# Attention scores of a head pair on separate 64-row halves of the array, issued in turn

## The edit

Queries are copied once, unpadded, into `q_full`. The scores of the units 2m and 2m+1 are issued together: for each half of the query tokens first the head in rows 0 to 63, then the head in rows 64 to 127, each into its own bank, eight instructions in a row. One signal is given per pair. The pairs are issued in slots 0, 2, 6, 10, 14, 18, 22 and 28; before, the units were issued in slots 0, 1, 2, 4, 6, ..., 28. A pair waits for both of its banks. The order of banks is unchanged, and so is everything else in the slots.

```diff
 def scores_at(s):
-    return s if s < 2 else unit_at(s, -2)
+    return {0: 0, 28: 7}.get(s, (s + 2) // 4 if s % 4 == 2 and s < 26 else None)
...
-            q_only = [[sb(f"q_only{j}{r}", [P, NT]) for r in range(4)] for j in range(2)]
+            q_full = [sb(f"q_full{r}", [P, NT]) for r in range(4)]
...
-            def pe_scores(pe, body, u, count):
-                p, b, j = head_of(u)
-                wait(pe, relu_done, count(z_before(u) + 1, UNITS))
+            def pe_scores(pe, body, m, count):
+                p, b, _ = head_of(2 * m)
+                wait(pe, relu_done, count(max(z_before(2 * m), z_before(2 * m + 1)) + 1, UNITS))
...
                 for c in range(2):
                     q0 = b * TP + c * IC
-                    last = nc.tensor.matmul(z[Z_BANK[u]][0:NI[c], c * TP:(c + 1) * TP], q_only[j][p][:, q0:q0 + NI[c]],
-                                            k_full[p][:, b * TP:(b + 1) * TP], start=True, stop=True)
+                    for j in range(2):
+                        rows = slice(j * DH, (j + 1) * DH)
+                        last = nc.tensor.matmul(z[Z_BANK[2 * m + j]][0:NI[c], c * TP:(c + 1) * TP], q_full[p][rows, q0:q0 + NI[c]],
+                                                k_full[p][rows, b * TP:(b + 1) * TP], start=True, stop=True)
                 last.then_inc(z_done, 1)
...
-                        for j in range(2):
-                            rows = slice(j * DH, (j + 1) * DH)
-                            last = nc.scalar.activation(q_only[j][arg][rows, :], sh[rows, 0:NT], ACT.Copy, scale=DH ** -0.5)
-                        last.then_inc(free, 1)
+                        nc.scalar.activation(q_full[arg][:], sh[:, 0:NT], ACT.Copy, scale=DH ** -0.5).then_inc(free, 1)
...
-                dve.wait_ge(z_done, count(u + 1, UNITS))
+                dve.wait_ge(z_done, count(u // 2 + 1, UNITS // 2))
...
-                    for r in range(4):
-                        nc.vector.memset(q_only[0][r][DH:P, :], 0.0)
-                        nc.vector.memset(q_only[1][r][0:DH, :], 0.0)
```

## The computation

```python
q, k, v = (to_heads(t) for t in jnp.split(layernorm(h) @ W_qkv, 3, axis=-1))   # 8 heads of 64
sim = jnp.einsum('bhid,bhjd->bhij', q, k) * 64 ** -0.5
out = jnp.einsum('bhij,bhjd->bhid', sparsemax(sim), v)      # sparsemax: relu(sim - tau), tau per row
h = h + merge_heads(out) @ W_out + b_out
h = h + shared_experts(layernorm(h)) + routed_top2_experts(layernorm(h))
```

## Where the time went without the edit

| | before |
|---|---|
| runs | 3138.05 us median (3135.6 to 3144.44) |
| profiled execution | 3134.94 us, span 3133.1 us, mean granted clock 0.97 |
| TensorE / VectorE / ScalarE busy | 2930.2 (94%) / 1933.5 (62%) / 1640.6 (52%) us |
| chain that ended last | TensorE 69%, VectorE 6%, ScalarE 5%, issue 4% |
| TensorE lines in that chain | values L811 12%, scores L775 11%, v L745 7%, transposes L797 6% |
| stretch 300 to 2600 us (attention) | TensorE busy 2166.24, VectorE 1694.93, ScalarE 1292.37 of 2300 us |

### Its profile

One profiled execution on the slowest core, in us unless ns is written; L12 is line 12 of the kernel. 1 busy time (PEld: TensorE's weight loads), 2 busy tenths in 40 slices (PEclk: granted clock), 3 DMA queues, 4 the chain that ended last, 5 costly groups with the idle time before them and its releaser, 6 DMA issues.

```text
span 3133.1 us, 52665 instructions
## 1 busy us (share of the span) xinstructions
PE 2930.2 (94%) x14052; PEld 2183.5 (70%) x14052; DVE 1933.5 (62%) x7302; ACT 1640.6 (52%) x3235; POOL 872.6 (28%) x768
## 2 busy tenths in 40 slices
PE   7999799999999999999999999999999996999997
PEld 5888567677777676777776767777676664677775
DVE  3221577777777777777777777777777752233332
ACT  2210355556555555565555555655655553555554
POOL 0000111111122111111221111112211124787887
PEclk9999899999999999999999999999999998999998
DMA  5331400000000000000000000000000007899997
GB/s 168 138 107 65 159 20 17 24 16 16 16 18 21 16 19 22 16 16 16 19 20 16 22 19 16 16 16 20 19 16 25 13 14 194 208 217 217 212 217 151
DMA packets 145336, 200.23 MB, mean 64 GB/s; under 512 B 45808, under 2 KB 120944, under 8 KB 145136
## 3 DMA queue, kind: packets, MB, share of 16 engines
q1 hardware_dynamic: 80960, 164.06, 17.0%
q0 software_dynamic: 62592, 34.19, 7.8%
q10 hardware_dynamic: 1584, 0.15, 0.0%
HBM read 140.27 MB, written 59.94 MB: 64 GB/s over the span
## 4 chain that ended last, share of the span: by engine, by line
PE 69%; DVE 6%; ACT 5%; issue 4%; DMA 3%; DVEq 1%; SPq 1%; POOL 1%; ACTq 0%; POOLq 0%
PE bank L811 12%; PE bank L775 11%; PE bank L745 7%; PE bank L797 6%; PE bank L786 5%; PE bank L720 5%; PE bank L1377 5%; PE bank L740 5%; DMA wx<-wext 3%; DVE z_rest L995 2%; PE bank L694 2%; PE bank L691 2%; PE bank L681 2%; PE bank L683 1%; PE bank L682 1%
## 5 line engine op out<-in xcount | busy, mean ns | idle before, releaser
L866 ACT ACTIVATE a<-bank,ntau 111x221 f32<-111x221 f32 (+1 forms) x1024 | 397.3, 442 | 302.5 <-DVE ntau L1008 301.6
L811 PE MATMUL bank<-at_full,v_full 111*128 111x222 f32 (+1 forms) x2048 | 503.7, 369 | 11.5 <-ACT at_full L882 11.5
L882 ACT ACTIVATE at_full<-bank 111x442 f32<-111x442 f32 x512 | 275.6, 538 | 453.9 <-PE bank L797 453.7
L775 PE MATMUL bank<-k_full,q_only 128*111 128x222 f32 (+1 forms) x2048 | 489.6, 362 | 10.9 <-ACT a L866 10.9
L811 PEld LDWEIGHTS bank<-at_full,v_full 111*128 111x128 f32 (+1 forms) x2048 | 375.0, 196 | 162.0 <-issue 91.8
L992 DVE MAX8 cand<-bank 111x8 f32<-111x221 f32 (+1 forms) x1024 | 352.5, 386 | 209.3 <-PE bank L775 175.3
L1487 POOL DMA_INDIRECT out_T<-yrow,ids x264 | 407.1, 1542 | 131.5 <-issue 79.6
L775 PEld LDWEIGHTS bank<-k_full,q_only 128*111 128x111 f32 (+1 forms) x2048 | 360.4, 180 | 65.2 <-ACT a L866 30.3
L995 DVE MATCH_REPLACE8 z_rest<-cand,bank 111x221 f32<-111x221 f32 (+1 forms) x1024 | 380.3, 380 | 0.3 <-issue 0.3
L999 DVE MAX8 cand<-z_rest 111x8 f32<-111x221 f32 (+1 forms) x1024 | 354.7, 384 | 38.6 <-issue 0.9
L1090 POOL DMA_INDIRECT bins<-xrow,slot_i x256 | 349.0, 1363 | 87.1 <-issue 74.9
(11 more groups left out here) (175 smaller groups left out, 4239.4 us busy)
## 6 DMA issues: line engine op xcount, KB each, us to landing
wb<-wblk SPq DMA_DIRECT2D x88, 768.0 KB
raw<-in_xT SPq DMA_DIRECT2D x32, 792.0 KB, 5.5
xr<-bins SPq DMA_DIRECT2D x88, 216.0 KB, 2.8
h_scratch<-stage SPq DMA_DIRECT2D x8, 888.0 KB, 4.9
h_next<-h_scratch SPq DMA_DIRECT2D x32, 222.0 KB, 6.1
h_res<-h_scratch SPq DMA_DIRECT2D x32, 222.0 KB, 2.5
out_T<-brow SPq DMA_DIRECT2D x32, 222.0 KB
wblk<-wpack SPq DMA_DIRECT2D x9, 512.0 KB, 2.9
```

The source lines that it names most:

```text
L775: last = nc.tensor.matmul(z[Z_BANK[u]][0:NI[c], c * TP:(c + 1) * TP], q_only[j][p][:, q0:q0 + NI[c]], k_full[p][:, b * TP:(b + 1) * TP], s ...
L811: last = nc.tensor.matmul(y[:, b * TP:(b + 1) * TP], v_full[0:n, b, jc, cols], at_full[u % 2][0:n, jc, :], start=u == 0 and jc == 0, stop= ...
L866: last = nc.scalar.activation(a[u % 2][0:NI[c], c, 0:T], z[Z_BANK[u]][0:NI[c], c * TP:c * TP + T], ACT.Relu, bias=ntau[0:NI[c], u, c:c + 1])
```

## Timing with the edit

The kernel now needs 5.5% more time.

The kernel became slower: 3309.61 us median (3300.79 to 3326.41) against 3136.82 us before (one run more than in the table above), a ratio of 1.0553 (95% interval 1.0507 to 1.0599). That is 172.8 us, or 5.4 us for each of the 32 groups. The profiled execution took 3308.62 us.

What follows compares the result with a forecast made beforehand. TensorE was taken to bind most attention slots, VectorE as dense from unit 10 to 14. Savings of 1.9 to 4.5 us a group against 0.5 to 1.5 lost: net about 2.2, times 32 groups 70 us, giving 3068 us (2985 to 3150).

Steps and rivals of the forecast that it cites:

- That two products on separate halves of the rows overlap: Paired score products on TensorE: the deciding point, shown by no earlier row; whole overlap makes a pair cost 0.91 us.
- the prediction's other case: Paired scores on TensorE: products overlap but eight weight loads come one after the other, 1.44 us a pair, saving 0.38.
- The rival that nothing overlaps: Score halves do not overlap: nothing saved, later starts remain, 1 to 1.5 us a group, about 3180 us; one in five.
- What a pair saves: TensorE's score time: 0.91 us at whole overlap, 0.38 with serial loads; about five of eight pairs, 1.9 to 4.5 a group.
- the later starts: Pair 7's and pair 1's waits for attention and the later layer norm's mean: together 0.5 to 1.5 us a group.
- the late start of the last pair: Pair 7 needs unit 13's attention, so unit 14's threshold waits some 3 us, mostly covered by TensorE's other work.
- The wait for the attention of unit 0, ahead of units 2 and 3: Pair 1 waits for unit 0's attention, ended at 1244.1, where unit 2's scores ran at 1241.99.
- the norm: The layer norm's mean behind pair 1's scores comes later too; counted within the 0.5 to 1.5 us a group.

## Review

### Why the prediction was wrong

The prediction was 3068 us, faster; the kernel took 3309.6 us, slower by 172.8 us. The main cause is the waiting that comes with issuing two units at once, for two banks and for a later slot, and not the work of the half-row products. When pairs and half rows were kept, and only the banks and the last pair's slot were changed so that the two long waits went, the time fell from 3309.6 to 3170.3 us. With pairs but with padded 128-row products the kernel took 3391.5 us, 257 us above the kernel before; the half rows inside the pairs gave 82 us of that back. The two costs do not add up: half rows issued one unit at a time, without pairs, also lost 166 us (3302.4 us), and pairs over half rows lost hardly more (173 us), because a pair adds its waits but overlaps its products and steps into half rows once for two units.

- **That two products on separate halves of the rows overlap: right.** Eight instructions of a pair took 1.01 us; four of one unit had taken 0.91. The Trainium skill, "TensorE: Matmul & The Clock Gate", Part 3, says that matmuls in different row groups run at the same time, and the trace agrees with these numbers. That the eight weight loads still come one after the other, 1.44 us a pair, was the prediction's other case; they took 0.65 us. The rival that nothing overlaps, with its 3180 us, was thus ruled out, though its side, slower, came true.
- **What a pair saves, put at 0.38 to 0.91 us, or 1.9 to 4.5 us a group for five of the eight pairs: the sum held, by luck.** By TensorE's starts a pair saves 0.37 us, just below the range; over all eight pairs that is 3.0 us a group, and the half rows inside the pairs gave back 82 us, or 2.6 us a group. The price of a unit's scores was read from the length of the row, 0.91 us, while the next instruction starts after 0.75. And the step to half rows and back was not in the sum: it costs about 0.37 us. With single units over half rows the weight loads stood idle 0.28 and 0.29 us at the two sides of a unit's scores. The Trainium skill, "TensorEngine Tiling (Array Packing)", Key Properties, says that changing the tiling mode drains TensorE; it gives no price. The trace agrees, as the loads wait where the rows change, and 0.37 us is what it cost in this kernel.
- **That the later starts cost 0.5 to 1.5 us a group: the step that failed.** With pairs over padded 128-row products they cost 257 us / 32 = 8.0 us a group, and the last pair alone 79 us / 32 = 2.5 us. The prediction saw the late start of the last pair and said that "TensorE's other work in those slots covers most of it". TensorE's work did go on, but it was not TensorE that counted there: VectorE, which works without a gap from unit 10 on at 3.0 us a unit, stood still for 3.82 us, and when that pair alone was split, 79 us came back. The error was to weigh a new wait against the engine that is busiest on average, and not against the one that has no slack in those slots, though the prediction itself calls VectorE as dense there.
- **The wait for the attention of unit 0, ahead of units 2 and 3: seen, but half of its price missed.** By its rows the pair would start some 2 us later (1244.1 against 1241.99), and with the last pair and the norm this was put at 0.5 to 1.5 us a group. TensorE idled 3.5 us in it and came out at a granted clock of 0.50: the pair then took 1.83 us, not 1.01, and VectorE's step to unit 2 grew from 3.85 to 6.07 us. Filling the idle time with useless products brought the mean granted clock from 0.93 back to 0.97 and gained 27.5 us in spite of the work. Giving that pair a free bank alone gained only 18.6 us: the step to unit 2 came back to 3.85 us, but TensorE then waited 3.03 us for the norm's squares, and VectorE's steps to unit 4 and unit 14 grew by 0.9 us each. Why the step to unit 14 grew was not tested.
- **Two theories fell on the way.** That half rows cost nothing by themselves fell with the 3302.4 us; that the step to half rows was the main loss of the change as well fell with the 3391.5 us of pairs that never make it. Of the last 36 us, between 3170.3 us and the kernel before, the cause stays open.

### What to carry to other kernels

Issuing two producers together needs both of their buffers free at the same time, so with a ring of three banks it leaves one bank of slack instead of two: count for each issue what must have ended first, slot by slot, and look at the engine that has no gap there. Half-row products paid only in company here: alone they cost 166 us, in pairs the overlap saved 0.75 us against 0.37 paid for the step into half rows and out again. Price a pipelined product by the distance of two starts, not by the length of its row.

### What was not expected of the hardware

- Around products over 64 rows that stood between products over 128 rows, the weight loads were not ahead of their products: they began with them, after 0.28 and 0.29 us of idle time, where over 128 rows they began 0.18 us earlier. Four single-unit instructions took 1.00 us, against 0.91 to 1.00 over 128 rows, but the stretch around them grew from 1.89 to 2.26 us.
- After 3.2 to 3.5 us of idle TensorE the next products ran at about half their speed (1.82 and 1.83 us for 1.01), at a granted clock of 0.50, the lower of TensorE's two levels of 2.4 and 1.2 GHz; with the same time filled the clock was 1.00 and they took 1.01 us.
- Twelve filler instructions of 444 columns, two to a product, took 4.63 us back to back, about 0.38 us each by their starts.
